# A graph kernel's edge sum with six pairs of rows in flight, its one-hots made on ScalarE, its indices loaded by the chunk, and three smaller moves around it

### What does this kernel compute?

```python
# layer 1
e = relu(ea @ ee_w1 + ee_b1) @ ee_w2 + ee_b2
agg = segment_sum(x[src] + e, dst)                 # the edge sum
h = (1.0 + eps) * x + agg
h = relu(_ln(h @ w1 + b1, g1, be1))
h = relu(_ln(h @ w2 + b2, g2, be2))
out = relu(_ln(x + h @ w3 + b3, bn_g, bn_b))
x1 = layernorm(x + out)
# layer 2
mean, var = jnp.mean(x1, axis=0), jnp.var(x1, axis=0)       # statistics of x1
h = (x1 - mean) * rsqrt(var + EPS) * gamma + beta
feat_in, feat_out = h @ W_in + b_in, h @ W_out + b_out
a_in = segment_sum(feat_in[src] * iw[:, None], dst)
a_out = segment_sum(feat_out[dst] * ow[:, None], src)
xi, hh = concatenate((a_in, a_out), axis=1) @ W_x2i + b_x2i, h @ W_h2h
input_gate, new_gate = sigmoid(i_i + h_i), tanh(i_n + h_n)  # halves of xi and hh
h = new_gate + input_gate * (h - new_gate)                  # the gates
return layernorm(x1 + h)
```

### Which lines change?

- `sum_edges`: the ring of gathered pairs has six slots (`RING`) where it had five; what was tied to five pairs only because a third has five is now `THIRD_PAIRS`. The gather's index is loaded for a chunk of 30 tiles, issued during the chunk before, where it was loaded for ten tiles once the third before had almost been summed. The one-hots move from VectorE (one equality over 1280 columns) to ScalarE: for each tile |near - iota| as a 128x128 activation, then relu(1 - gap) over all ten. Some buffers share memory to make room.
- `prepare`: x is loaded in seven parts through ScalarE's queue; x + b2 is added by VectorE and not by GpSimd; addition, scaling, high and low parts and the stores of the table go before the sorting work, the fill of the hidden part is taken between them.
- `node_network` takes the statistics of x1 block by block on VectorE; `make_tables` keeps only the last, shorter block's.
- `gates` has five buffers of turned blocks (`TURNS`) in PSUM, before three.

The diff, cut to its core (lines of "..." stand for what is left out: buffers that share memory, and `RING` turned into `THIRD_PAIRS`):

```diff
--- before
+++ after
@@ -56,7 +56,8 @@
 BODY = 2 * PAIRS
-RING = 5
+THIRD_PAIRS = THIRD // 2
+RING = 6
 assert BODY % RING == 0
@@ -112,6 +113,7 @@
             "far_ones": sb("far_ones", [P, 1]),
+            "stats": sb("stats", [P, CC, NB, 6]),
             "rank": sb("rank_sb", [P, TILES], BF16),
@@ -215,7 +217,7 @@
-        loaded, x_loaded = n.sem("loaded"), n.sem("x_loaded")
+        loaded, x_loaded = n.sem("loaded"), [n.sem(f"x_loaded{q}") for q in range(NB // SEED)]
         ident0, pool_done, ones_set = n.sem("ident0"), n.sem("pool_done"), n.sem("ones_set")
@@ -237,7 +239,12 @@
             sp.dma_start(eps[:], row(a["eps"])).then_inc(loaded, 16)
-            sp.dma_start(acc[:, :, 0:C], a["x"].rearrange("(b p) c -> p b c", p=P)).then_inc(x_loaded, 16)
+            table = dram["x_plus_b2"].rearrange("(b p) c -> p b c", p=P)
+            for q in range(QS):
+                blocks = slice(q * SEED, (q + 1) * SEED)
+                sp.wait_ge(low_ready, q + 1)
+                sp.dma_start(table[:, blocks, 0:C], high[:, q % 2]).then_inc(xb_stored[q % 2], 16)
+                sp.dma_start(table[:, blocks, C:2 * C], acc[:, blocks, C:2 * C]).then_inc(xb_stored[q % 2], 16)
             sp.wait_ge(base_ready, 1)
...
@@ -270,12 +271,6 @@
                                     pattern=[[-1, P]], channel_multiplier=1).then_inc(pool_done, 1)
-            pool.wait_ge(loaded, 96)
-            pool.wait_ge(x_loaded, 16)
-            for q in range(QS):
-                blocks = slice(q * SEED, (q + 1) * SEED)
-                nc.gpsimd.tensor_tensor(acc[:, blocks, C:2 * C], acc[:, blocks, 0:C],
-                                        b2[:].unsqueeze(1).to_broadcast([P, SEED, C]), ALU.add).then_inc(xb_ready, 1)
@@ -292,19 +287,26 @@
         def _(act):
-            act.wait_ge(loaded, 96)
             for q in range(QS):
                 blocks = slice(q * SEED, (q + 1) * SEED)
-                act.wait_ge(acc_ready, q + 1)
+                act.dma_start(acc[:, blocks, 0:C], a["x"].rearrange("(b p) c -> p b c", p=P)[:, blocks, :]
+                              ).then_inc(x_loaded[q], 16)
+            act.wait_ge(loaded, 96)
+
+            def hidden_of_none(q):
+                act.wait_ge(xb_stored[q % 2], q // 2 * 32 + 32)
+                nc.scalar.activation(acc[:, q * SEED:(q + 1) * SEED, C:2 * C],
+                                     b1[:].unsqueeze(1).to_broadcast([P, SEED, C]), ACT.Relu)
+
+            for q in range(QS):
+                blocks = slice(q * SEED, (q + 1) * SEED)
                 if q >= 2:
-                    act.wait_ge(xb_stored[q % 2], q // 2 * 32)
+                    hidden_of_none(q - 2)
+                act.wait_ge(xb_ready, q + 1)
                 nc.scalar.activation(high[:, q % 2].bitcast(F32R), acc[:, blocks, C:2 * C], ACT.Copy
                                      ).then_inc(high_ready, 1)
-            for k in range(2):
-                act.wait_ge(xb_stored[k], (QS + 1 - k) // 2 * 32)
-            for q in range(QS):
-                nc.scalar.activation(acc[:, q * SEED:(q + 1) * SEED, C:2 * C],
-                                     b1[:].unsqueeze(1).to_broadcast([P, SEED, C]), ACT.Relu)
+            for q in range(QS - 2, QS):
+                hidden_of_none(q)
@@ -323,6 +325,26 @@
             v.tensor_reduce(chunk_min[:], chunks(near), AX, ALU.min).then_inc(min_ready, 1)
+            then(v.tensor_scalar(eps[:], eps[:], 1.0, None, ALU.add))
+
+            def low_parts(q):
+                blocks = slice(q * SEED, (q + 1) * SEED)
+                v.wait_ge(high_ready, q + 1)
+                v.wait_ge(acc_ready, q + 1)
+                v.tensor_tensor(acc[:, blocks, C:2 * C].bitcast(F32R), acc[:, blocks, C:2 * C], high[:, q % 2], ALU.subtract
+                                ).then_inc(low_ready, 1)
+
+            for q in range(QS):
+                blocks = slice(q * SEED, (q + 1) * SEED)
+                v.wait_ge(x_loaded[q], 16)
+                v.tensor_tensor(acc[:, blocks, C:2 * C], acc[:, blocks, 0:C],
+                                b2[:].unsqueeze(1).to_broadcast([P, SEED, C]), ALU.add).then_inc(xb_ready, 1)
+                if q:
+                    low_parts(q - 1)
+                v.wait_ge(xb_ready, q + 1)
+                v.scalar_tensor_tensor(out=acc[:, blocks, 0:C], in0=acc[:, blocks, 0:C], scalar=eps[:, 0:1],
+                                       in1=acc[:, blocks, C:2 * C], op0=ALU.mult, op1=ALU.add).then_inc(acc_ready, 1)
+            low_parts(QS - 1)
             v.tensor_tensor(loop[:], srcf[:], near, ALU.is_equal)
@@ -384,19 +406,6 @@
-            v.wait_ge(x_loaded, 16)
-            then(v.tensor_scalar(eps[:], eps[:], 1.0, None, ALU.add))
-            v.wait_ge(xb_ready, QS)
-            for q in range(QS):
-                blocks = slice(q * SEED, (q + 1) * SEED)
-                v.scalar_tensor_tensor(out=acc[:, blocks, 0:C], in0=acc[:, blocks, 0:C], scalar=eps[:, 0:1],
-                                       in1=acc[:, blocks, C:2 * C], op0=ALU.mult, op1=ALU.add).then_inc(acc_ready, 1)
-            for q in range(QS):
-                blocks = slice(q * SEED, (q + 1) * SEED)
-                v.wait_ge(high_ready, q + 1)
-                v.tensor_tensor(acc[:, blocks, C:2 * C].bitcast(F32R), acc[:, blocks, C:2 * C], high[:, q % 2], ALU.subtract
-                                ).then_inc(low_ready, 1)
-
@@ -405,15 +414,14 @@
         n = Cleared(nc, "sum1", s)
-        index = n.sb("index", [P, 2, THIRD], I32)
-        attr = n.sb("attr", [2 * EC, 2, RING, P])
+        index = n.sb("index", [P, 2, CT], I32)
+        attr = n.sb("attr", [2 * EC, 2, THIRD_PAIRS, P])
         w1 = n.sb("w1", [2 * EC, C])
-        b1 = n.sb("b1", [P, C])
-        b1_part = n.sb("b1_part", [P, 3, C], BF16)
-        b1_rest = n.sb("b1_rest", [P, 2, C])
         b1_row = n.sb("b1_row", [P, 3])
...
         hot = n.sb("hot", [P, 2, THIRD, P], F32R)
+        gaps = n.sb("gaps", [P, THIRD, P], BF16)
+        one = n.sb("one", [P, 1])
         terms = n.sb("terms", [P, RING, 2, 2, 2, C])
...
@@ -469,7 +480,7 @@
         def _(sp):
-            sp.dma_start(b1[:], row(a["ee_b1"])).then_inc(b1_loaded, 16)
+            sp.dma_start(b1, row(a["ee_b1"])).then_inc(b1_loaded, 16)
             for j in range(2):
@@ -494,15 +505,21 @@
-            def body(i, first=False):
+            def load_index(c, k):
+                sp.dma_start(index[:, k, :], a["src"][:, bass.ds(c * CT, CT)]).then_inc(index_loaded[k], 16)
+
+            def body(i, first=False, last=False):
                 for q in range(6):
...
                     if not first or q >= 2:
-                        sp.wait_ge(summed, (i * 6 + q - 1) * RING)
+                        sp.wait_ge(summed, (i * 6 + q - 1) * THIRD_PAIRS)
                         sp.sem_inc(turns_sp, 1)
                     tile = (i * 6 + q) * THIRD
-                    load_attr(k, tile, RING)
-                    sp.dma_start(index[:, k, :], a["src"][:, bass.ds(tile, THIRD)]).then_inc(index_loaded[k], 16)
+                    load_attr(k, tile, THIRD_PAIRS)
+                    if q == 1:
+                        load_index(i * 2 + 1, 1)
+                    if q == 4 and not last:
+                        load_index(i * 2 + 2, 0)
                     if not first or q:
@@ -514,8 +531,12 @@
-            bodies_of(sp, body)
-            sp.wait_ge(summed, (bodies * 6 - 1) * RING)
+            load_index(0, 0)
+            body(0, first=True)
+            with sp.Fori(1, bodies - 1) as i:
+                body(i)
+            body(bodies - 1, last=True)
+            sp.wait_ge(summed, (bodies * 6 - 1) * THIRD_PAIRS)
             load_attr(0, TILES, 2)
@@ -532,15 +553,15 @@
                 for u in range(BODY):
-                    r, k = u % RING, (u // RING) % 2
-                    if u % RING == 0:
-                        pool.wait_ge(index_loaded[k], (i * 3 + u // (2 * RING)) * 16 + 16)
+                    r, k, v = u % RING, u // PAIRS, u % PAIRS
+                    if v == 0:
+                        pool.wait_ge(index_loaded[k], i * 16 + 16)
                         pool.sem_inc(turns, 1)
...
                     for j in range(2):
-                        tile = 2 * (u % RING) + j
+                        tile = 2 * v + j
                         pool.indirect_dma_start(
@@ -553,10 +574,10 @@
-                k, at = (u // RING) % 2, u % RING
+                k, at = (u // THIRD_PAIRS) % 2, u % THIRD_PAIRS
                 n_pair = i * BODY + u
                 if at == 0:
-                    pe.wait_ge(attr_loaded[k], (i * 3 + u // (2 * RING)) * 32 + 32)
+                    pe.wait_ge(attr_loaded[k], (i * 3 + u // (2 * THIRD_PAIRS)) * 32 + 32)
                 if not isinstance(n_pair, int) or n_pair >= 2:
...
@@ -652,6 +673,26 @@
+
+            def distances(i, q, tiles):
+                third = i * 6 + q
+                if 0 in tiles and (not isinstance(third, int) or third):
+                    act.wait_ge(hot_ready, third)
```

(96 more changed lines are left out.)

### What does the profiler show before the change?

One profiled execution on the slowest core, in us unless ns is written; L12 is line 12 of the kernel. 1 busy time (PEld: TensorE's weight loads), 2 busy tenths in 40 slices (PEclk: granted clock), 3 DMA queues, 4 the chain that ended last, 5 costly groups with the idle time before them and its releaser, 6 DMA issues. The chain is left out here.

```text
span 6886.3 us, 107612 instructions
## 1 busy us (share of the span) xinstructions
PE 5864.0 (85%) x27431; PEld 3523.9 (51%) x27431; DVE 4913.4 (71%) x9899; ACT 2263.9 (33%) x4792; POOL 3446.3 (50%) x3259
## 2 busy tenths in 40 slices
PE   0888888888888879999999689999999999998676
PEld 0444444444444445555555356666666666666332
DVE  6889999999899954444444677777777878776233
ACT  1222222332222223333333044444444444443111
POOL 1777777777777720000000077777777777774000
PEclk9999999999999989999999799999999999999888
DMA  4888888888888840000000556565656656555111
GB/s 164 251 255 256 258 259 258 255 256 257 257 253 261 259 134 5 5 5 5 5 5 5 181 178 182 174 184 175 181 167 184 186 172 186 166 177 137 53 42 33
DMA packets 625564, 1106.48 MB, mean 161 GB/s; under 512 B 129763, under 2 KB 403366, under 8 KB 624934
## 3 DMA queue, kind: packets, MB, share of 16 engines
q0 software_dynamic: 207360, 637.22, 31.5%
q1 hardware_dynamic: 364118, 352.52, 16.1%
q10 hardware_dynamic: 53712, 112.61, 5.0%
HBM read 942.97 MB, written 159.03 MB: 160 GB/s over the span
## 5 line engine op out<-in xcount | busy, mean ns | idle before, releaser
L1518 POOL DMA_INDIRECT sum_rows<-feat_in,sum_index x1620 | 1763.8, 1089 | 2062.2 <-DMA sum_index<-in_src 1504.7
L544 POOL DMA_INDIRECT sum_terms<-x_plus_b,sum_index x1620 | 1653.3, 1021 | 648.7 <-issue 443.1
L1545 PE MATMUL sum_ps_out<-sum_part,sum_near 128*128 128x512 f32 (+1 forms) x2808 | 1266.5, 574 | 54.9 <-ACT sum_part L1626 41.4
L582 PE MATMUL sum_ps<-sum_terms,sum_hot 128*128 128x512 f32 x3240 | 1000.2, 431 | 281.2 <-DMA sum_terms<-x_plus_b,sum_index 213.7
L1668 DVE SCALAR_TENSOR_TENSOR sum_rows<-sum_rows,sum_iw,sum_high 128x256 fp32r<-128x256 f32 x1620 | 672.8, 480 | 466.0 <-ACT sum_high L1618 465.1
L1618 ACT ACTIVATE sum_high<-sum_rows,sum_iw 128x256 fp32r<-128x256 f32 x1620 | 681.9, 496 | 895.2 <-DMA sum_rows<-feat_in,sum_index 854.4
L652 ACT ACTIVATE sum_terms<-sum_ps_h 128x512 fp32r<-128x512 f32 x812 | 485.6, 598 | 1435.2 <-PE sum_ps_h L567 1433.3
L582 PEld LDWEIGHTS sum_ps<-sum_terms,sum_hot 128*128 128x128 f32 x3240 | 569.9, 193 | 597.8 <-issue 262.5
L1535 PEld LDWEIGHTS sum_ps_part<-sum_right,sum_left 128*128 128x128 f32 x5292 | 681.0, 194 | 258.0 <-issue 149.2
L1535 PE MATMUL sum_ps_part<-sum_right,sum_left 128*128 128x128 f32 x5292 | 726.5, 280 | 86.0 <-DVE sum_right L1681 84.9
L1681 DVE TENSOR_SCALAR sum_right<-iota,sum_record 128x128 f32<-128x128 f32 x2646 | 756.1, 366 | 0.0
(11 more groups left out here) (226 smaller groups left out, 6777.1 us busy)
## 6 DMA issues: line engine op xcount, KB each, us to landing
hot<-sum_hot SPq DMA_DIRECT2D x162, 640.0 KB
sum_hot<-hot ACTq DMA_DIRECT2D x324, 320.0 KB
sum_near<-feat_out SPq DMA_DIRECT2D x702, 128.0 KB, 2.7
sum_attr<-in_edge_attr SPq DMA_DIRECT2D x324, 160.0 KB, 4.9
sum_terms<-x_plus_b,sum_index POOLq DMA_INDIRECT x1620, 3.7
sum_rows<-feat_in,sum_index POOLq DMA_INDIRECT x1620
acc<-in_x SPq DMA_DIRECT2D x1, 6272.0 KB, 26.8
x_plus_b<-prep_high SPq DMA_DIRECT2D x7, 896.0 KB, 4.4
```

The lines of the kernel that those rows point to most:

```text
L544: pool.indirect_dma_start(out=terms[:, r, j, 0, :, :].rearrange("p h c -> p (h c)"), out_offset=None, in_=dram["x_plus_b2"], in_offset=bas ...
L582: mm = nc.tensor.matmul(ps[:], hot[:, (u // RING) % 2, 2 * (u % RING) + j, :], terms[:, r, j, :, half, :].bitcast(F32R), start=v + j + hal ...
L1518: pool.indirect_dma_start(out=rows[:, r, j, :], out_offset=None, in_=dram["feat_in"], in_offset=bass.IndirectOffsetOnAxis(ap=index[:, g // ...
L1545: mm = nc.tensor.matmul(ps_out[:, k, 0:size, :].rearrange("p j n -> p (j n)"), near[:, c % WIN, k * P:(k + 1) * P], part[:, c % 2, 0:size, ...
```

### What were the times without the change?

| what | value |
|---|---|
| time before, median of 3 runs | 6885.29 us (6873.01 to 6888.67) |
| the profiled execution: time, span | 6888.08 us, 6886.3 us |
| PE busy, of the span | 5864.0 us (85%) |
| PEld busy | 3523.9 us (51%) |
| DVE busy | 4913.4 us (71%) |
| ACT busy | 2263.9 us (33%) |
| POOL busy | 3446.3 us (50%) |
| mean granted clock of TensorE | 0.963 of full speed |

### Did it help?

Faster: a run takes 5.8% less time than it did.

The changed kernel takes 6481.06 us (median, 6472.72 to 6486.69) against 6885.43 us before (6873.01 to 6888.67). The ratio is 0.9415, with a 95% interval of 0.9399 to 0.9431: 404 us less, where 315 were forecast. The profiled execution has a span of 6470.9 us, 415 us less than the one of before.

The account below looks back on a forecast made before the run. GpSimd was taken to pace the edge sum, with TensorE waiting for the mix in the gates. Edge sum 140, preparation 35, tables 20 and gates 120 us made 315 us, so 6885 - 315 = 6570 us, range 6450 to 6700.

Parts of the forecast that it names:

- The edge sum: Edge sum: earlier index loads and a sixth slot remove most of GpSimd's 204 us of waits; 140 us less.
- the tables' term: Tables: the statistics' 20.1 us move into a stage where TensorE sets the pace; 20 us less.
- the gates' term: Gates: five turn buffers remove TensorE's 121.5 us wait for the mix; first matmuls may shorten too; 120 us less.
- The sixth slot: Edge sum: a sixth ring slot removes most of GpSimd's 77.3 us wait for a free slot.
- ScalarE's share: Edge sum: ScalarE takes on 1620 distance tiles, 473 us, and 162 wide activations, 211 us.
- The feared rival: Edge sum: ScalarE's bursts delay the relu, a pair takes 3.35 us, the kernel 7080 us; chance of slower 0.03.
- Preparation: Preparation: additions cost VectorE 14 us, a 20.5 us wait and some 30 us of stores and fills go; 35 us less.

### Why was the prediction right, and where a term was mis-sized?

The kernel went from 6885 to 6481 us, where 6570 us (6450 to 6700) had been forecast from four terms. The main cause of the gain is the gates: five buffers of turned blocks in place of three are worth 200 of the 404 us. With three buffers put back alone the changed kernel took 6681.5 us instead of 6481.1. The edge sum follows with 138 us, then preparation with 38 and the tables with 23 us. The total lay within the range, but only the tables' term came out both in size and by the reason given; the gates' term was 81 us too small, and those of the edge sum and of preparation matched their sizes in good part by luck.

**The gates were forecast at 120 us and gave 201.** This is the step that missed most in size. The wait itself was read rightly: before, TensorE stood still 2.64 us in front of every one of the later blocks, until VectorE had mixed an earlier one, 121.5 us in sum, and with five buffers it no longer does. What was put at nothing in the sum (it was only said that the first matmuls behind the gap might get shorter too) is the clock. In TensorE's timeline of before, the four matmuls behind the gap take 3.27 us:

```profile
6600.49 0.41 PE L1915 MATMUL gates_ps_t<-ident,acc 128*128 128x128 f32 x2 [2.64 <-DVEq L1988]
6600.74 0.38 PE L1917 MATMUL gates_ps_t<-ident,gates_h_t 128*128 128x128 f32 x2
6600.96 3.27 PE L1928 MATMUL gates_ps_g<-gates_w_h,gates_h_t 128*128 128x512 f32 x4
6604.02 2.24 PE L1930 MATMUL gates_ps_g<-gates_w_x,acc 128*128 128x512 f32 x4
6606.09 1.88 PE L1934 MATMUL gates_ps_g<-gates_w_x,gates_sums_t 128*128 128x512 f32 x4
6610.61 0.41 PE L1915 MATMUL gates_ps_t<-ident,acc 128*128 128x128 f32 x2 [2.64 <-DVEq L1988]
```

and in that of after each four of the same twelve matmuls take 1.88 us, with no gap:

```profile
6301.08 1.88 PE L1964 MATMUL gates_ps_g<-gates_w_h,gates_h_t 128*128 128x512 f32 x4
6302.80 1.88 PE L1966 MATMUL gates_ps_g<-gates_w_x,acc 128*128 128x512 f32 x4
6304.52 1.88 PE L1970 MATMUL gates_ps_g<-gates_w_x,gates_sums_t 128*128 128x512 f32 x4
6306.23 0.38 PE L1951 MATMUL gates_ps_t<-ident,acc 128*128 128x128 f32 x2
```

A block went from 10.12 us (6600.49 to 6610.61) to 5.58 us (6300.65, where it was turned, to 6306.23). Of the 4.5 us, 2.64 are the gap; the other 1.9 are the same matmuls at the full clock. The granted clock in the gates was 0.84 on average before and 0.98 after, a mixture of the two levels of 1.2 and 2.4 GHz. The block of before shows both, in four stretches: the gap, the first 0.8 us of work, 3.3 us at half the clock, and the rest (columns: stretch, its length, busy time of PE, PEld, DVE, ACT and POOL, granted clock, DMA share, GB/s):

```profile
6597.85:6600.50 2.65, 0.01 (x1) 0.04 (x1) 2.37 (x6) 0.72 (x2) 0.00 (x0) 1.00 0.00 0
6600.50:6601.30 0.80, 0.80 (x5) 0.65 (x6) 0.55 (x2) 0.14 (x1) 0.00 (x0) 1.00 0.00 0
6601.30:6604.60 3.30, 3.30 (x5) 1.35 (x4) 0.00 (x0) 0.24 (x1) 0.00 (x0) 0.50 0.29 82
6604.60:6607.97 3.37, 3.37 (x8) 1.14 (x6) 0.00 (x0) 0.00 (x0) 0.00 (x0) 0.98 0.00 0
```

That the gap is the cause and nothing else in the changed kernel is shown by a kernel with three buffers in which TensorE, in the place of waiting, multiplied something that nobody reads: it was busy 126 us more on that and still took 6609.5 us against 6681.5, the granted clock back at 0.98 and the first matmuls at 601 ns instead of 913. In the gates themselves the filled gap won 74 us (491.8 to 417.6). So the gap cost its own length, and some 74 us more through the clock. The Trainium skill, in "TensorE: Matmul & The Clock Gate", section "What's actually happening", says that the array's default state is the throttled one and that activity releases it, with only two states seen; the run with the filled gap agrees.

The rows that could have sized it stood in the profile before, 6380 to 6886 us: one form of matmul took 919 ns on average in the first four of a block, 650 ns in the next four and 592 ns in the last:

```profile
L1930 PE MATMUL gates_ps_g<-gates_w_x,acc 128*128 128x512 f32 x196 | 102.8, 650 | 0.0
L1934 PE MATMUL gates_ps_g<-gates_w_x,gates_sums_t 128*128 128x512 f32 x196 | 92.1, 592 | 0.0
```

196 matmuls at 327 ns too much are 64 us, and 196 at 58 ns add 11: an estimate of 75 us, near what the filled gap brought.

**The edge sum was forecast at 140 us and gave 138, but not for the reason given.** The forecast took the 126.7 us of index wait and the 77.3 us of slot wait of GpSimd as what would go, and took something off. Loading the index by the chunk alone, in the kernel before, won only 35 us (40 us in the edge sum): the index wait fell to 4.1 us and the wait for a free slot rose to 181.1 us, since VectorE, busy 92% of the time, now set when a pair was summed. Moving the one-hots to ScalarE without the chunk's index (and with six slots) won nothing at all in this stage: 2301.9 us from first to last gather, 2295.0 before. The six combinations that were run:

| index by the chunk | one-hots on ScalarE | slots | first to last gather, us |
|---|---|---|---|
| no | no | 5 | 2295.0 |
| yes | no | 5 | 2254.6 |
| yes | no | 6 | 2253.4 |
| no | yes | 6 | 2301.9 |
| yes | yes | 5 | 2167.6 |
| yes | yes | 6 | 2157.5 |

Two limits stood at nearly the same height: the loop from a sum over the load of an index to the next gathers, near 2300 us, and VectorE, near 2254 us. Lifting the higher one alone wins the 40 us down to the other, lifting the lower one alone wins nothing, and lifting both wins 138 us, down to near the pace of GpSimd itself: 1662.5 us of gathers and 420.5 us of issue are 2083 of the 2157.5 us. That both limits were there is shown by the table; that the first is the loop over the index is read from the waits (94.6 us for the index and 100.1 us for a slot came back with the index of ten tiles), and why it costs as much with ScalarE's one-hots as without stays open. The step that failed is that the waits for index and slot would go by themselves: the forecast saw the first limit and the last, mentioned the one-hots' 238 us but gave them no part in the sum. With the chunk's index and six slots but the one-hots on VectorE the stretch got 42 us shorter, not 140. That 140 came out near 138 is luck.

**The sixth slot was to remove most of the 77 us of slot wait; it did not.** 75.5 us were left with six slots, and with five put back the kernel took 6489.5 us, 8 us more, within the intervals; the stretch of the edge sum was 2167.6 us, where three traces with six slots had 2157.5, 2159.3 and 2168.5. A slot comes free by the sum; a likely reading, not tested, is that when the sum is late for another reason a slot more only lets GpSimd run ahead once.

**ScalarE's share was forecast at 684 us and was 759 us.** Of it 537.7 us are the distances, where 473 were forecast from a row of 292 ns, and 220.9 us the wide activations, where 211 were. A distance lasted 392 ns; as successive ones overlap, each added 332 ns of busy time (537.7 us over 1622). By the Trainium skill, "ScalarE: Activation LUTs", section "What ACT_TABLE_LOAD costs", an activation whose bias is a pointer operand takes about 280 ns and 0.833 ns a column; for 128 columns that is an estimate of 387 ns. The trace agrees, with 392. The feared rival, that these bursts make the relus so late that the kernel gets slower, did not come true: VectorE's wait for the relu rose from 194 to 319 us, but the 240 us of one-hots that it no longer makes left it room. With the one-hots back on VectorE the kernel was 96 us slower.

**Preparation was forecast at 35 us and gave 38, by luck.** The forecast took VectorE's 14 us more, 20.5 us of waiting less and some 30 us of stores and fills. Where the stage's work lies is read from two instructions of VectorE's sorting work, one early in it and its last, before:

```profile
26.79 1.85 DVE L334 TENSOR_TENSOR prep_blk<-prep_blk,prep_tmp 128x1620 f32<-128x1620 f32 x1
...
94.78 0.14 DVE L385 CAST far_count<-prep_total 1x1 int32<-1x1 f32 x1
```

and after:

```profile
74.81 1.85 DVE L356 TENSOR_TENSOR prep_blk<-prep_blk,prep_tmp 128x1620 f32<-128x1620 f32 x1
...
118.29 0.14 DVE L407 CAST far_count<-prep_total 1x1 int32<-1x1 f32 x1
```

The work on x, now ahead, makes the first of them start 48.0 us later, and the way from the last of them to the first gather shrank from 74.0 to 12.0 us: together 14 us less, where 35 had been forecast. The other 24.5 us lie between the two, 68.0 us before and 43.5 after, and no term named them. Before, seven tiny operations of VectorE on 54 columns took 2.6 or 3.9 us each while GpSimd added x and b2, 25.9 us in sum; after, they take 0.19 to 0.25 us each. That they go by what GpSimd does is read from the traces alone and was not isolated by a run.

**The tables were forecast at 20 us and gave 23**, and the node network, which took the statistics over, changed by 1 us, as forecast.

### What carries over to other kernels?

When a wait on one engine is to be removed, ask which limit stands next, and look for an engine over 90% busy in the same stretch: here, in the edge sum, loading the index earlier won 40 us by itself, the relief of VectorE nothing by itself, and both 138. When TensorE waits a little in every step, price the wait and the clock: look for one form of matmul that has two durations in the same stage, and count the difference as part of the gain. A filler of useless matmuls in the gap is a quick test of whether the clock is the cause, and here it won 72 us against the same kernel with the gap left empty. When a term comes out at the right size, look in the trace whether the waits that it named are the ones that went.

### What did the runs show of the hardware that was not expected?

- With TensorE standing still 2.64 us in every block of about 10 us, its granted clock fell to the lower level again and again (0.84 on average in the gates, 0.98 with the gap gone): in the block shown above it was still full in the gap and in the 0.8 us behind it, then half for 3.3 us. 128x512 fp32 matmuls took 1057 ns (median of the first four of a block) against 592 ns; with the gap filled their median was 592 ns.
- VectorE operations on 54 columns took 3879 ns beside a GpSimd addition of 3957 ns, and 192 ns without it. The first two lines are of before, the third is of after (shortest, median, longest ns, then first and last start):

```profile
L277 POOL TENSOR_TENSOR acc<-acc,prep_b x7: 3955/3956/3962, 30.8 to 54.3; 128x1792 f32<-128x1792 f32 x7
L348 DVE CAST prep_base_f<-prep_base_i x1: 3879/3879/3879, 38.7 to 38.7; 128x54 f32<-128x54 int32 x1
```

```profile
L370 DVE CAST prep_base_f<-prep_base_i x1: 192/192/192, 80.6 to 80.6; 128x54 f32<-128x54 int32 x1
```

  The length of the slow one is nearly that of one GpSimd instruction, as if each had waited for one to end. The Trainium skill, "GPSIMD Engine Reference", section "1. Specifications", says that GpSimd shares its SBUF interfaces with VectorE, with contention against VectorE instructions in a two-port mode or with two SBUF inputs. The lengths here fit such contention; which mode these operations ran in, no run here shows.
